# Late sums of a graph network: splitting the loads of x and of four edge tables, and moving the integer work on the tables

### What is the reference?

```python
# layer 0
msg = gate * h[dst] * (cw * mj)[:, None]
agg = segment_sum(msg, src) / clip(segment_sum(mj, src), 1e-8)[:, None]
x = layernorm(x + layernorm(x + agg) * gamma + beta)
# layer 1
h1 = relu(einsum('ni,rij->nrj', x, weight1) + bias1)
h2 = einsum('nrj,rjo->nro', h1, weight2)
msg = h2[src, rel_type] * norm
x = layernorm(x + relu(segment_sum(msg, dst) + bias2))
```

### Which lines change?

x is loaded in four quarters, issued behind the row loads 3, 5, 7 and 9, and each of the four tables in four quarters, issued behind the row loads 4, 8, ... 64. GpSimd's three instructions are gone. VectorE masks the destinations in slice 106 (in slice 24 before) and makes the row numbers in slice 118 with one instruction that multiplies and adds; ScalarE converts the masked destinations in the last slice, 129.

```diff
--- before.py
+++ after.py
@@ -1495,6 +1495,7 @@
         COLS = [P, NG, TILES]
         BEGUN = NG - FIRST_SUM
         BACKS = 3
+        QUARTERS = 4
         LATE = CHUNKS * BINS - BEGUN
         LEFT = LATE - BINS
         LAST_SLICE = LEFT + 8 * (NORM_STEPS + 1) + 14
@@ -1524,6 +1525,7 @@
         zeroed = sem("zeroed")
         masked = sem("masked")
         tables = sem("tables")
+        lows = sem("lows")
         back_in = [sem(f"back_in{u}") for u in range(BACKS)]
         key_ready = sem("key_ready")
         first_rest = sem("first_rest")
@@ -1567,30 +1569,28 @@
 
             for i in range(BACKS):
                 load(i)
-            sp.dma_start(x[:], t["x"]).then_inc(nodes_in, 16)
             sp.wait_ge(zeroed, 4)
             for half in range(2):
                 sp.dma_start(c["wb"][half * H:(half + 1) * H, :, half * H:(half + 1) * H],
                              t["wb"].rearrange("(q b) i o -> b i q o", b=2)[half]).then_inc(c["wb_done"], 16)
-            for i in range(BACKS, 12):
+            tables_in = [(dst, t[name], n) for dst, name in ((dst_i, "dst"), (c["row_all"], "src"), (rel_i, "rel"), (c["norm_all"], "norm"))
+                         for n in range(QUARTERS)]
+            for i in range(BACKS, LATE):
                 load(i)
-            for dst, name in ((dst_i, "dst"), (c["row_all"], "src"), (rel_i, "rel"), (c["norm_all"], "norm")):
-                sp.dma_start(dst[:], t[name]).then_inc(edges_in, 16)
-            for i in range(12, LATE):
-                load(i)
-            sp.wait_ge(edges_in, 64)
+                if i in (3, 5, 7, 9):
+                    own = slice((i - 3) // 2 * BLOCKS // 4, (i - 1) // 2 * BLOCKS // 4)
+                    sp.dma_start(x[:, own, :], t["x"][:, own, :]).then_inc(nodes_in, 16)
+                if i % 4 == 0 and i // 4 <= len(tables_in):
+                    dst, whole, n = tables_in[i // 4 - 1]
+                    own = slice(n * NG // QUARTERS, (n + 1) * NG // QUARTERS)
+                    sp.dma_start(dst[:, own, :], whole[:, own, :]).then_inc(edges_in, 16)
+            sp.wait_ge(edges_in, 64 * QUARTERS)
 
         def pool_all(pool):
             for buffer in (c["wb"], x1T, h1T):
                 nc.gpsimd.memset(buffer[:], 0.0).then_inc(zeroed, 1)
             pool.wait_ge(zeroed, 3)
             pool.sem_inc(zeroed, 1)
-            pool.wait_ge(edges_in, 64)
-            nc.gpsimd.tensor_scalar(c["row_all"][:], c["row_all"][:], float(RELS), None, ALU.mult).then_inc(masked, 1)
-            pool.wait_ge(masked, 2)
-            nc.gpsimd.tensor_copy(c["low_all"][:], dst_i[:]).then_inc(tables, 1)
-            nc.gpsimd.tensor_tensor(c["row_all"][:], c["row_all"][:], rel_i[:], ALU.add).then_inc(tables, 1)
-            pool.wait_ge(tables, 2)
 
         def act_all(act):
             def square(n):
@@ -1641,6 +1641,10 @@
                     root(at(s, 11)[0] * 2)
                 if at(s, 15):
                     root(at(s, 15)[0] * 2 + 1)
+                if s == LAST_SLICE - 1:
+                    act.wait_ge(masked, 1)
+                    act.activation(c["low_all"][:], dst_i[:], ACT.Copy).then_inc(lows, 1)
+            act.wait_ge(lows, 1)
             for h in range(2):
                 act.wait_ge(h2_out[h], 16 * NORM_STEPS)
 
@@ -1743,7 +1747,7 @@
                 if i == 0:
                     v.wait_ge(added, min(LEFT + (j + 1) * NORM_TILES, LATE))
                     if j == 0:
-                        v.wait_ge(nodes_in, 16)
+                        v.wait_ge(nodes_in, 64)
                     then(v.tensor_scalar(m[:], c["agg0"][:, own, H], 1e-8, None, ALU.max))
                     then(v.reciprocal(m[:], m[:]))
                     then(v.tensor_tensor(y[:], c["agg0"][:, own, 0:H], wide(m[:]), ALU.mult))
@@ -1784,9 +1788,6 @@
                 if s + 1 < LATE:
                     find(s + 1)
                     rests(s + 1)
-                if s == 24:
-                    v.wait_ge(edges_in, 64)
-                    v.tensor_scalar(dst_i[:], dst_i[:], P - 1, None, ALU.bitwise_and).then_inc(masked, 1)
                 if s < LATE:
                     merge(s)
                 if at(s, 16):
@@ -1795,6 +1796,12 @@
                     norm(*at(s, 8, 8))
                 if s < LATE:
                     add(s)
+                if s == LATE + 2:
+                    v.wait_ge(edges_in, 64 * QUARTERS)
+                    v.tensor_scalar(dst_i[:], dst_i[:], P - 1, None, ALU.bitwise_and).then_inc(masked, 1)
+                if s == LATE + 14:
+                    v.scalar_tensor_tensor(c["row_all"][:], c["row_all"][:], float(RELS), rel_i[:], ALU.mult, ALU.add).then_inc(tables, 1)
+            v.wait_ge(tables, 1)
 
         @block.sync
         def _(sp):
```

### What did one profiled run look like?

One profiled execution on the slowest core, in us unless ns is written; L12 is line 12 of the kernel. 1 busy time (PEld: TensorE's weight loads), 2 busy tenths in 40 slices (PEclk: granted clock), 3 DMA queues, 4 the chain that ended last, 5 costly groups with the idle time before them and its releaser, 6 DMA issues. The chain is left out here.

```text
span 8913.8 us, 167589 instructions
## 1 busy us (share of the span) xinstructions
PE 5207.0 (58%) x47508; PEld 4473.5 (50%) x47508; DVE 5126.5 (58%) x10496; ACT 3649.5 (41%) x7173; POOL 6178.1 (69%) x6478
## 2 busy tenths in 40 slices
PE   3666668888888888888476333333333333333332
PEld 3555557777777777777355333333333333333332
DVE  8766668888888888888695322332332232232233
ACT  0888888888888888888333000000000000000000
POOL 0677777777777777777402777777777777777775
PEclk9888888888888888888697555555555555555555
DMA  3444445555555545555332111111111111111111
GB/s 118 114 108 107 109 110 131 134 133 135 133 132 134 133 133 134 133 133 132 112 114 80 20 20 20 20 20 20 20 20 20 20 20 20 20 20 20 20 20 27
DMA packets 563849, 682.54 MB, mean 77 GB/s; under 512 B 198451, under 2 KB 425419, under 8 KB 562187
## 3 DMA queue, kind: packets, MB, share of 16 engines
q1 hardware_dynamic: 343147, 497.99, 21.4%
q0 software_dynamic: 206848, 162.58, 9.2%
q10 hardware_dynamic: 13728, 20.45, 0.6%
HBM read 565.14 MB, written 115.30 MB: 76 GB/s over the span
## 5 line engine op out<-in xcount | busy, mean ns | idle before, releaser
L2114 POOL DMA_INDIRECT e_rows_of<-h_rows,e_turn_row x3232 | 3051.7, 944 | 1328.5 <-issue 893.5
L802 POOL DMA_INDIRECT sorted_rows<-e_row,e_place x3232 | 3097.5, 958 | 1246.8 <-issue 977.6
L2164 PE MATMUL e_ps_sum<-e_rows_of,e_same 128*128 128x48 f32 x6464 | 1462.3, 413 | 2593.5 <-DMA e_rows_of<-h_rows,e_turn_row 2593.5
L2164 PEld LDWEIGHTS e_ps_sum<-e_rows_of,e_same 128*128 128x128 f32 x6464 | 1409.2, 330 | 2646.7 <-issue 2646.7
L2187 DVE SCALAR_TENSOR_TENSOR agg<-e_ps_sum,in_first,agg 128x48 f32 x404 | 108.0, 267 | 2830.0 <-PE e_ps_sum L2164 2830.0
L2144 ACT ACTIVATE e_turn_row<-row_all 128x8 int32 x400 | 83.4, 209 | 3915.0 <-DMA e_rows_of<-h_rows,e_turn_row 3915.0
L2197 DVE TENSOR_SCALAR e_same<-e_ps_iota,low_all,norm_all 128x128 f32<-128x128 f32 x3232 | 1063.2, 401 | 0.0
L874 PE MATMUL e_ps_gate<-w2b,silu 113*128 113x96 f32 x3232 | 580.3, 338 | 662.8 <-DVE e_row L968 637.5
L814 ACT ACTIVATE e_ps_gate<-e_ps_gate,e_cw_adapt,cw_all 128x48 f32<-128x48 f32 x3232 | 942.6, 372 | 44.7 <-DVE e_cw_adapt L961 42.3
L874 PEld LDWEIGHTS e_ps_gate<-w2b,silu 113*128 113x128 f32 x3232 | 523.0, 243 | 824.1 <-issue 814.7
L938 PE MATMUL e_ps_emb<-e_back,e_in_node 128*128 128x49 f32 x5920 | 711.2, 275 | 0.0
(11 more groups left out here) (208 smaller groups left out, 7619.0 us busy)
## 6 DMA issues: line engine op xcount, KB each, us to landing
e_ids<-ids SPq DMA_DIRECT2D x808, 256.0 KB
e_back<-sorted_rows SPq DMA_DIRECT2D x296, 250.0 KB
e_attr<-in_attr SPq DMA_DIRECT2D x808, 80.0 KB
e_ids<-ids SPq DMA_DIRECT2D x404, 128.0 KB
sorted_rows<-e_row,e_place POOLq DMA_INDIRECT x3232
e_rows_of<-h_rows,e_turn_row POOLq DMA_INDIRECT x3232, 2.4
s_back<-sorted_rows SPq DMA_DIRECT2D x104, 250.0 KB, 2.6
e_window<-window_rows SPq DMA_DIRECT2D x404, 60.8 KB
```

The costliest lines, as they stand in the source:

```text
L802: nc.gpsimd.indirect_dma_start(t["sorted_rows"], bass.IndirectOffsetOnAxis(ap=place[tt.u][:, k:k + 1], axis=0), row[:, tt.u, k, :], None). ...
L2114: nc.gpsimd.indirect_dma_start(rows_of[:, s, k, :], None, t["h2"], bass.IndirectOffsetOnAxis(ap=turn_row[s][:, k:k + 1], axis=0)).then_inc ...
L2164: last = pe.matmul(ps_sum[u % 2][:, 0:H], same[:, u % 2, k, :], rows_of[:, u, k, :], start=(k == 0), stop=(k == TILES - 1))
```

### What were the times without the change?

| | us |
|---|---|
| median of 3 runs | 8912.49 |
| the profiled execution | 8915.55, span 8913.8 |
| late sums, first cast of VectorE to the last store's issue | 4363.0 to 4813.8 |
| VectorE busy in 4500 to 4750 | 48 of every 50 |
| VectorE busy in 4350 to 4400, 4400 to 4450 | 31.3, 35.9 of 50 |
| GpSimd on the tables: multiply at 4415.8, convert at 4473.5, add at 4476.4 | 8.40, 2.88, 7.29 |
| the same VectorE instructions elsewhere: subtraction for the key (128x10), product with rstd, with gamma | 0.17, 0.56, 0.56 |
| one early slice of VectorE (4381.70 to 4384.40) | 2.70 |

### What was predicted before the run?

The prediction took VectorE to set the end of the late sums, about 450 us. There 34.7 us would go, less what the pieces, mask and conversion add: net about 31 us off, 8881 us, range 8874 to 8892.

### Did it help?

The kernel needs nearly the same time, 0.37% less.

The kernel after takes 8877.72 us (median of 6 runs, 8876.58 to 8878.43) against 8911.42 us for the kernel before (median of 6 runs, 8908.70 to 8912.51): 33.7 us less, ratio 0.9963 with a 95% interval of 0.9950 to 0.9975. The forecast was 8881 us, 31 us less.

The account below looks back on a forecast made before the run.

Parts of the forecast that it names:

- The sum of what goes away: Late sums, VectorE: waits for row loads, instructions lengthened beside GpSimd's, and the mask go away, together 34.7 us.
- The reading that GpSimd's work causes VectorE's long instructions: Late sums: a subtraction lasted 7.82 us instead of 0.17 while GpSimd multiplied; later products cost 9.1 us more.
- The reading that the long waits come from what is issued ahead in the queue: Late sums: VectorE waited 3.10 us for a row load queued behind x and 13.03 us behind the four tables.
- The allowances for what comes: Late sums: x pieces 0 to 3 us together, mask 0.4 us, ScalarE's conversion at the end 0.5 us.
- The spare time of a row load: Early slices: load issued about 4.3 us before VectorE asks, lands in 2.6 us, so some 1.7 us spare.
- the prediction's own rule: Early slices: pieces fit into a row load's some 1.7 us spare; table quarter about 1.1 us, x quarter 1.8 us.
- The way to the other side: Load queue: each of 20 pieces costs the next load 2.6 us, 52 us in all, 8930 us; slower had chance 0.02.

### Why was the prediction right?

The main cause: in the late sums VectorE sets the end, and the kernel before kept it from working for some 34 us of them, in two separate ways. One was what stood ahead of the row loads in the load queue: VectorE waited 17.6 us for row loads, of which 13.0 us stood behind four whole tables, and 2.2 us are left after the change. The other was GpSimd: its three instructions on the tables held VectorE for 16.75 us beyond what its own instructions need (7.65 + 2.43 + 6.67). With the new loads alone the kernel took 14.8 us less than the kernel before, with the new place of the integer work alone 18.7 us less, with both 33.7 us less; the halves add up to 33.5.

- **The sum of what goes away** was put at 34.7 us: 3.10 + 13.03 us of waits for row loads, 16.75 us of instructions that GpSimd held, 1.83 us of mask. It held. By the traces it is 15.4 us of waits for row loads, 16.75 us of VectorE held by GpSimd, and 1.7 us of the mask, which now lies where VectorE used to wait for ScalarE (those waits fell by 1.7 us). Together 33.9 us, and the late sums became 33.96 us shorter.
- **The reading that GpSimd's work causes VectorE's long instructions** held. With the loads spread out but the integer work still on GpSimd, a 49-column add that lasts 0.21 us elsewhere began 0.07 us after GpSimd's multiplication of 8.40 us and lasted 8.12 us, though the DMA engines were busy for only 16% of its last 6 us. With the tables still loaded whole but the integer work taken off GpSimd, the subtraction that had lasted 7.82 us lasted 0.18 us. The Trainium skill, page "SBUF — State Buffer", section "Who interferes with whom", says that a VectorE instruction with two inputs in SBUF contends with a GpSimd instruction that reads SBUF, and calls the ports they share an exclusive lock. The trace agrees: the add ended 0.2 us before GpSimd's multiplication by the records.
- **The reading that the long waits come from what is issued ahead in the queue** held. With the same quarters issued one after the other VectorE waited 14.86 us once, and with whole tables 16 row loads apart at most 1.59 us. The Trainium skill, page "DMA: Bandwidth & Descriptors", section "Queues, rings and completion order", says that each DMA engine consumes a ring's descriptors in order; the 13.03 us that VectorE waited for a row load behind 6464 KB agree with it. No run loaded the tables through another queue, so whether the order in this queue or the time of the DMA engines as such holds the row load up is not separated.
- **The allowances for what comes** were too large, and that is the 3 us between forecast and result. The forecast of some 31 us is the 34.7 us less 3.9: 3 us for x in quarters (the upper end of the 0 to 3 it gave), 0.4 us for the mask and 0.5 us for ScalarE's conversion at the end. About 1.0 us came: one wait of 0.74 us behind x (none with the new loads alone), about 0.1 us of the mask, and 0.13 us more from the last store to layer 1.
- **The spare time of a row load** was misread, and did no harm by luck. The prediction took a row load to be issued 4.3 us before VectorE asks for it, at 4382.8, and so had 1.7 us to spare. But 4382.8 is the end of TensorE's sum; the issue starts at 4383.59, 3.5 us before, which with a landing of 2.6 us leaves 0.9 us. By the prediction's own rule, a piece costs its transfer less the spare time, the 20 pieces would then cost about 7 us by its own 1.1 and 1.8 us a piece. What it left out made up for it: a piece is issued 1.8 to 2.3 us ahead of the next early row load (4382.34 and 4384.65 in the kernel after), and a table quarter needs an estimated 1.0 us, a quarter of x 1.5 us, because the four whole tables of the kernel before landed 3.9 us apart (6.6, 10.0, 13.4 and 16.8 us after issues some 0.5 us apart). A whole table, 3.9 us by the same landings, cost 0 to 1.59 us in slices with a norm in them, where the next row load followed 3.2 to 4.4 us later.
- **The way to the other side**, a whole landing of 2.6 us for each of the 20 pieces, did not come: 19 of the pieces cost VectorE nothing visible, and with the new loads alone all 20.

### What carries over to other kernels?

A bulk load that is needed late should go into a load queue piece by piece between the small loads that are needed soon, no larger than what one step has to spare; here cutting it without spreading it left a wait of 14.86 us. When a short VectorE instruction shows a duration of several microseconds, compare its end with GpSimd's instructions: the held time stands in VectorE's duration and not among its waits, and where VectorE sets the end of a stage, as here, it is lost to the whole stage. Integer work on a table that nobody needs yet can fit into the waits of the engines' last steps: here 1.84 us of mask cost about 0.1 us and 2.90 us of conversion ran beside a store.

### What did the runs show of the hardware that was not expected?

- GpSimd's time for the tables was 8.40 + 2.88 + 7.29 = 18.6 us. VectorE does the multiplication and the addition in one instruction of 3.52 us, and ScalarE converts as fast as GpSimd (2.90 against 2.88 us).
- Not only instructions with two inputs are held: a subtraction on 128x10 (7.82 us in the kernel before) and a product with a constant on 128x8 (2.83 us with the new loads and GpSimd's work left as it was) have one input in SBUF and lasted until GpSimd was done. In the kernel after, the first such subtraction still lasts 1.98 us, to 4366.40, and GpSimd's clearing of a buffer ends at 4366.37. No run took the clearing away, so that link is only argued.
- Sixteen loads issued in a row took the sync queue 8.5 us (4396.56 to 4405.07), 0.53 us each. VectorE started on the row load behind them 20.8 us after the first issue, against 19.0 us with the same bytes in four loads.
